# A fused vision block: the scan's step parts on ScalarE from two PSUM banks, one exponential for both halves, later transposes of y; one tap window of the filter stage loaded in two parts

### What is the reference?

```python
# layer 0, for each order k and each channel d
delta = softplus(dts + dt_proj_b)
for t in range(L):                                   # L = 4096
    dA = exp(delta[..., t, None] * A)                # A: 16 states
    h = dA * h + (delta[..., t] * u[..., t])[..., None] * B[..., t]
    y[..., t] = einsum('bkdn,bkn->bkd', h, C[..., t])
y = y + u * D
# layer 1, for each of four lengths T / frac, frac in (1, 2, 4, 8)
out = einsum('btkd,k,kde->bte', U_plus, s, Mpp) + einsum('btkd,k,kde->bte', U_minus, s, Mpm)
# U_plus, U_minus: causal convolutions of the input with 16 long filters
```

### What was edited?

Scan stage: the two parts of delta, which VectorE made from one PSUM bank (L745 and L748), are made by ScalarE (`Relu` for max(v, 0), `Abs` for |v|), half 0 from bank `p_prep` and half 1 from bank `p_b`; both products of TensorE stand at state 2 in place of states 3 and 4. The exponential runs once over both halves with scale -1, at state 6 together with the logarithm. Other steps of the preparation move by one or two states. Filter stage: window part "w" becomes "w" and "v" with a wait each, and the building of the mixing weights, two calls of `build`, becomes four shorter calls at slots 3 to 6. The semaphores of the attention stage are freed by hand.

```diff
@@ TensorE, scan stage
             def turn_b(c):
                 pe.wait_ge(s["xd_kept"], START + c.g + 1)
-                pe.wait_ge(s["b_kept"], START + c.g)
+                pe.wait_ge(s["step_max"], START + c.g * 2 + 2)
                 pe.wait_ge(s["y_added"], START + (c.g * 2 + -2))
...
-                    pe.wait_ge(s["step_abs"], START + c.g * 2 + 1)
-                pe.matmul(p_prep[:, :], m.w_dt[0:NR, DT2 * c.k + t, :], xd[0:NR, :], start=True,
+                    pe.wait_ge(s["b_kept"], START + c.g)
+                pe.matmul((p_prep, p_b)[t][:, :], m.w_dt[0:NR, DT2 * c.k + t, :], xd[0:NR, :], start=True,
                           stop=True).then_inc(s["step_mm"], 1)
...
                 if t == 0:
                     pe.wait_ge(s["y_kept"], START + c.g + 1)
+                    pe.wait_ge(s["step_max"], START + c.g * 2 + (2 if c.last else 6 if c.following else 4))
...
-                    if not c.first and n in (5, 6):
-                        turn_y(Before(c), n - 5)
+                    if not c.first and n in (6, 7):
+                        turn_y(Before(c), n - 6)
                     if nxt:
                         if n == 0:
                             project(nxt)
-                        if n in (3, 4):
-                            step_product(nxt, n - 3)
-                        if n == 8:
+                        if n == 2:
+                            step_product(nxt, 0)
+                            step_product(nxt, 1)
+                        if n == 9:
                             turn_b(nxt)
@@ ScalarE, scan stage
+            def step_parts(c):
+                if not c.first:
+                    act.wait_ge(s["decay"], START + c.q * 2 + -2 * NS)
+                act.wait_ge(s["x_turned"], START + c.g * 2)
+                for t in range(DT2):
+                    act.wait_ge(s["step_mm"], START + c.g * 2 + (t + 1))
+                    bias = m.dt_b[:, DT2 * c.k + t:DT2 * c.k + t + 1]
+                    bank = (p_prep, p_b)[t]
+                    act.activation(softplus[:, t, :], bank[:, :], ACT.Abs, bias=bias).then_inc(s["step_abs"], 1)
+                    act.activation(step[:, c.parity, t, :], bank[:, :], ACT.Relu, bias=bias).then_inc(s["step_max"], 1)
+
             def step_exp(c):
                 act.wait_ge(s["step_abs"], START + c.g * 2 + 2)
-                for t in range(DT2):
-                    bias = m.dt_b[:, DT2 * c.k + t:DT2 * c.k + t + 1]
-                    last = act.activation(softplus[:, t, :], softplus[:, t, :], ACT.Exp, bias=bias)
-                last.then_inc(s["step_exp"], 1)
+                act.activation(softplus[:, :, :], softplus[:, :, :], ACT.Exp, scale=-1.0).then_inc(s["step_exp"], 1)
...
-            preparation = {1: keep_projection, 6: step_exp, 7: step_ln, 9: keep_b}
+            preparation = {1: keep_projection, 4: step_parts, 11: keep_b}
...
-                    if n == 3 and not c.first:
+                    if n == 2 and not c.first:
                         keep_y(Before(c))
                     if nxt and n in preparation:
                         preparation[n](nxt)
-                    if nxt and n in (10, 11):
-                        keep_x(nxt, n - 10)
+                    if nxt and n == 6:
+                        step_exp(nxt)
+                        step_ln(nxt)
+                    if nxt and n in (10, 12):
+                        keep_x(nxt, n // 2 - 5)
@@ VectorE, scan stage
-            def step_bias(c, t):
-                dve.wait_ge(s["step_mm"], START + c.g * 2 + (t + 1))
...
-                dve.tensor_scalar(step[:, c.parity, t, :], p_prep[:, :], bias, 0.0, ALU.add,
-                                  ALU.max).then_inc(s["step_max"], 1)
-                dve.wait_ge(s["step_max"], START + c.g * 2 + (t + 1))
-                dve.scalar_tensor_tensor(softplus[:, t, :], step[:, c.parity, t, :], -2.0, p_prep[:, :], ALU.mult,
-                                         ALU.add).then_inc(s["step_abs"], 1)
...
-                    if n in (6, 7) and not c.first:
-                        add_y(Before(c), n - 6)
-                    if nxt and n in (4, 5):
-                        step_bias(nxt, n - 4)
+                    if n in (7, 9) and not c.first:
+                        add_y(Before(c), n // 2 - 3)
@@ attention stage
-        sem = lambda n: ctx.enter_context(nc.semaphore("t_" + n))
+        sem = lambda n: nc.alloc_semaphore("t_" + n)
...
+    nc.clear_and_free_semaphores(list(s.values()))
+    nc.all_engine_barrier()
@@ filter stage
-    "w": [(1, 256, 256), (1, 512, 512), (5, 128, 512)],
+    "w": [(1, 256, 256), (5, 128, 256)],
+    "v": [(1, 512, 512), (5, 384, 512)],
 }
...
                 load("w", k)
+                load("v", k)
...
-                    if i == 16 and v == 1:
-                        pe.wait_ge(s["in_w"], START + n * (32 * len(RUNS["w"])) + 32 * len(RUNS["w"]))
+                    if i in (16, 18) and v == 1:
+                        half = "w" if i == 16 else "v"
+                        pe.wait_ge(s["in_" + half], START + n * 64 + 64)
...
-            def build(n, k, kind):
+            def sum_weights(n, k, kind):
 
                 if kind == 0:
                     dve.wait_ge(s["m_in"], START + n * 32 + 32)
+                else:
+                    dve.wait_ge(s["mix_now"], START + n * 2 + 1)
...
+            def scale_weights(n, k, kind):
                 for r in range(1, FRACS):
...
                     if i == 2:
                         if not first:
                             add(n + -1, 3)
-                        build(n, k, 0)
+                    if i in (3, 5):
+                        sum_weights(n, k, (i - 3) // 2)
+                    if i in (4, 6):
+                        scale_weights(n, k, (i - 4) // 2)
...
-                    if i == 11:
-                        build(n, k, 1)
```

More of the change, by code:

```diff
@@ L571, in body @@
                     project(c)
-                    turn_b(c)
                     step_product(c, 0)
                     step_product(c, 1)
+                    turn_b(c)
                     turn_x(c, 0)
@@ L669, in body @@
                     keep_projection(c)
+                    step_parts(c)
                     keep_b(c)
@@ L781, in body @@
                 if c.first:
-                    step_bias(c, 0)
-                    step_bias(c, 1)
                     begin_y(0)
@@ L807, in __init__ @@
         self.g, self.q, self.first = c.g + -1, c.q + -NS, False
+        self.last, self.following = False, not c.last
         self.last = False
@@ L1206 @@
     "y": [(3, 768, 768), (3, 1024, 1024), (7, 640, 1024)],
[1 row of a table removed]
-}
-HOME = {"a": 0, "x": 0, "b": 1, "y": 1, "c": 2, "w": 2, "near": 3}
+    "w": [(1, 256, 256), (5, 128, 256)],
+    "v": [(1, 512, 512), (5, 384, 512)],
+}
+HOME = {"a": 0, "x": 0, "b": 1, "y": 1, "c": 2, "w": 2, "v": 2, "near": 3}
+BEGIN = {"v": 386}
 WIDTH = (772, 772, 772, 642)
@@ L1218, in held_in @@
         return "c"
-    return {0: "near", 1: "w", 3: "x" if g < 8 else "y"}[v]
+    return {0: "near", 1: "w" if g % 2 == 0 else "v", 3: "x" if g < 8 else "y"}[v]
 def columns(name, vector, lag):
-    at = 0
+    at = BEGIN.get(name, 0)
     for v, low, top in RUNS[name]:
@@ L1594, in load @@
             def load(name, k):
-                at, home = 0, HOME[name]
+                at, home = BEGIN.get(name, 0), HOME[name]
                 view = window[home][:, :, 0:2 * WIDTH[home]].rearrange("p z (k w) -> p z k w", k=2)
```

### What does the profiler show before the change?

One profiled execution on the slowest core, in us unless ns is written; L12 is line 12 of the kernel. 1 busy time (PEld: TensorE's weight loads), 2 busy tenths in 40 slices (PEclk: granted clock), 3 DMA queues, 4 the chain that ended last, 5 costly groups with the idle time before them and its releaser, 6 DMA issues. The chain is left out here.

```text
span 6547.8 us, 128900 instructions
## 1 busy us (share of the span) xinstructions
PE 5769.2 (88%) x41691; PEld 5133.7 (78%) x41691; DVE 4636.9 (71%) x6690; ACT 3051.9 (47%) x5802; POOL 2737.6 (42%) x1648
## 2 busy tenths in 40 slices
PE   7799999999778999999997527999999979999998
PEld 5688888888657888888885415888888878888887
DVE  2799999999618999999995653556555565555554
ACT  2688888888537887888884211111111111111110
POOL 1688898889518898988893000000000000000000
PEclk8899999999889999999998868999999989999999
DMA  2455555554414555554542135666666666667665
GB/s 92 108 136 137 135 138 134 137 136 136 124 58 121 135 137 133 140 133 131 136 135 88 32 82 144 146 149 154 151 151 138 147 163 145 142 145 149 152 150 142
DMA packets 1081548, 858.30 MB, mean 131 GB/s; under 512 B 304598, under 2 KB 987446, under 8 KB 1046966
## 3 DMA queue, kind: packets, MB, share of 16 engines
q1 hardware_dynamic: 1080566, 844.65, 52.5%
q10 hardware_dynamic: 720, 10.49, 0.4%
HBM read 811.44 MB, written 43.55 MB: 131 GB/s over the span
## 5 line engine op out<-in xcount | busy, mean ns | idle before, releaser
L714 POOL TENSOR_TENSOR read<-state,c_wide 128x1024 f32<-128x1024 f32 x1024 | 2420.4, 2380 | 367.6 <-DVE state L763 361.3
L763 DVE TENSOR_TENSOR_SCAN state<-decay,carry,p_drive 128x512 f32<-128x512 f32 x1792 | 2152.8, 1260 | 53.8 <-POOL carry L718 24.8
L648 ACT ACTIVATE decay<-step,a_neg 128x512 f32<-128x512 f32 x2048 | 1422.2, 717 | 419.4 <-DVE state L763 405.3
L1646 PE MATMUL p_y<-window,x_high 128*128 128x256 f32 x7936 | 1497.4, 286 | 0.0
L1709 ACT COPY term_blocks<-p_s 128x256 f32<-128x256 f32 x832 | 310.4, 373 | 2184.8 <-PE p_s L1646 2184.8
L1646 PEld LDWEIGHTS p_y<-window,x_high 128*128 128x128 f32 x7936 | 1246.1, 191 | 0.0
L1646 PE MATMUL p_y<-window,x_low 128*128 128x256 f32 x3968 | 1134.2, 286 | 0.0
L542 PE MATMUL p_drive<-diag_b,xu_tok 128*128 128x128 f32 x8192 | 1068.4, 284 | 50.1 <-DVE state L763 50.1
L542 PEld LDWEIGHTS p_drive<-diag_b,xu_tok 128*128 128x128 f32 x8192 | 1006.2, 199 | 112.8 <-DVE state L763 107.8
L553 PE MATMUL p_y<-ident,read 128*128 128x128 f32 x8192 | 1077.6, 275 | 9.0 <-POOL read L714 5.9
L553 PEld LDWEIGHTS p_y<-ident,read 128*128 128x128 f32 x8192 | 940.1, 143 | 11.1 <-POOL read L714 11.1
(11 more groups left out here) (245 smaller groups left out, 5358.6 us busy)
## 6 DMA issues: line engine op xcount, KB each, us to landing
c_wide<-c_scratch SPq DMA_DIRECT2D x256, 1024.0 KB, 4.7
diag_b<-diag_scratch SPq DMA_DIRECT2D x256, 512.0 KB, 4.1
window<-taps_scratch SPq DMA_DIRECT2D x448, 257.0 KB, 6.3
window<-taps_scratch SPq DMA_DIRECT2D x768, 129.0 KB, 4.6
window<-taps_scratch SPq DMA_DIRECT2D x192, 513.0 KB, 7.2
window<-taps_scratch SPq DMA_DIRECT2D x64, 385.0 KB, 6.1
gate_scratch<-gate_out SPq DMA_DIRECT2D x16, 512.0 KB, 3.1
gate_in<-gate_scratch SPq DMA_DIRECT2D x8, 1024.0 KB, 6.4
```

The costliest lines, as they stand in the source:

```text
L648: act.activation(decay[:, n % 2, t, :], step[:, c.parity, t, :], ACT.Exp, scale=m.a_neg[:, DT2 * c.k + t, n:n + 1]).then_inc(s["decay"], 1)
L714: pool.tensor_tensor(read[:, n % 4, :, :], state[:, n % 4, :, :], wide, ALU.mult).then_inc(s["read_out"], 1)
L763: dve.tensor_tensor_scan(flip(state[:, n % 4, t, :], c), flip(decay[:, n % 2, t, :], c), flip(p_drive[:, n % 2, t, :], c), 0.0 if c.start ...
L1646: last = pe.matmul(out, x[:, source, blk, :], view[:, :, at:at + P][:, :, ::-1], start=first and x is m.x_high and z == 0, stop=True, skip ...
```

### How fast was the old version?

| what | value |
|---|---|
| median of three executions | 6563.44 us |
| the profiled execution's own time | 6549.5 us |
| its span | 6547.8 us, mean granted TensorE clock 0.953 |
| scan stages | about 480 to 1740 and 1940 to 3500 us of the span |
| filter stage | about 4200 to 6510 us of the span |
| busy share of the span | PE 88%, DVE 71%, ACT 47%, POOL 42% |

### What was predicted before the run?

VectorE was taken to bound the scan stage narrowly, TensorE the filter stage; 6563 - 140 (scan) - 75 (filter) = 6348 us, range 6265 to 6440 us, chance of faster by over 0.2% 0.94.

### Did it help?

The kernel now needs 1.5% less time.

The changed kernel takes 6463.49 us (median of four, 6459.43 to 6465.88) against 6560.16 us: a ratio of 0.9852, with a 95% interval of 0.9836 to 0.9867. It is faster, by 97 us where 215 us were predicted, and 23 us above the upper end of the range.

What follows compares the result with a forecast made beforehand.

Steps and rivals of the forecast that it cites:

- VectorE sets the pace of the scan stage: Scan stage: VectorE busy 44.65 of 46.90 us a chunk, narrowly the most; the change takes 2.85 us a chunk from it.
- ScalarE's four activations: Scan stage: ScalarE gets four activations from PSUM, 2.3 us by its 579 ns copy of the same shape.
- A chunk falls from 47.0 to 44.8 us: Scan stage: new chunk at 44.8 us against about 47.0, over 64 chunks -140 us.
- ScalarE's bursts: Scan stage, states 4 and 6: with only two decay buffers, VectorE waits for a decay, some 2 us a chunk.
- lumps: Scan stage: uneven work of the other engines costs the rest between about 43 us, if everything fitted, and 44.8 us.
- waiting for the step's product: Scan stage: VectorE waited 0.75 us a chunk for this product of TensorE; the wait should mostly go.
- The wait for the logarithm: Scan stage: VectorE waited 1.4 us a chunk for ScalarE's logarithm; the wait should mostly go.
- The filter stage gives 75 us from two waits: Filter stage: TensorE is the bound; most of two waits repeating once a filter, 51.5 and 34.1 us, goes: -75 us.
- The wait for the taps: Filter stage, slot 16: TensorE waits 51.5 us in all; most goes, as the window's first part is half the bytes.
- The wait for the join: Filter stage: TensorE waits 34.1 us for VectorE's join behind the weight building; most goes with building cut and moved.
- The barrier: The new barrier, in the attention stage, costs a microsecond or two.
- Slower by bursts that stall the scans by 6 us a chunk: Scan stage: with later transposes of y delaying TensorE 2 us, a chunk is 3 us longer, about 6680 us; slower 0.04.

### Why was the prediction right in direction and wrong in size?

- **VectorE sets the pace of the scan stage and is freed of two operations a half, 2.85 us a chunk: right.** They are gone. ScalarE's four activations last 0.68 us each but start 0.57 us apart (829.26, 829.83, 830.40, 830.97 us in the trace), so they take 2.3 us of its time a chunk, as was put from a plain copy.
- **A chunk falls from 47.0 to 44.8 us, which gives 140 us: wrong; this is the step that failed most.** The chunk fell to 46.2 us. With 23 us at the starts of the two images, which the sum did not have (ScalarE now makes the two parts while VectorE is in the 8.9 us operation that begins y, so the first sum of `step` begins at 192.5 us, not at 203.7 us), the scan stage gave about 65 us. The prediction allowed some 2 us a chunk of waits for ScalarE's bursts and a little for lumps; it read what ScalarE was given, and had no term for what the edit does to the order on TensorE. The main cause of the small gain is there: at state 2 the two products of the step stand ahead of the drive of state 4 and ahead of the last sum of the old chunk's y, and the copy of y, moved one state earlier, holds ScalarE's queue for that sum, 3.4 us a chunk. VectorE waits 1.67 us for the drive and then three times 0.7 us for decays. VectorE's account of a chunk: 2.85 us of operations, 0.75 us of waiting for the step's product and 0.8 us of waiting for the logarithm went, 4.4 us; 3.0 us of new idle time before the scans (1.1 to 4.1 us) and 0.6 us in the sum of `step` came. Part of the gain that was left is TensorE's clock, for which the prediction had no term either: before, it fell in 32 of 60 chunks, which were some 0.7 us longer for it, about 21 us in all by an estimate, and in the changed kernel it does not fall. With only the two products put behind the drive and the sum the kernel's ratio went from 0.985 to 0.971, about 94 us, and the chunk to 44.46 us. That this is near the 44.8 us of the prediction is in part luck: VectorE then waits for no decay, but 1.7 us a chunk for the drive of an odd state, and its sum is 0.85 us longer than before.
- **ScalarE's bursts at states 4 and 6 would cost VectorE some 2 us a chunk in waits for decays: the waits came, the cause was another, so the size was right by luck.** They were 39 us in 1000 us of the scan stage, 1.8 us a chunk. With the copy of y alone moved back by one state, and both bursts left as they are, they were 0.6 us. ScalarE can take the bursts as long as it does not come to them late.
- **The wait for the logarithm goes, 1.4 us a chunk: 0.8 us of it went, and most of that came back.** The wait is 0.6 us now, and the sum of `step` that follows it takes 1879 ns, not 1304 ns. It starts while GpSimd is in a multiplication, and ends nearly as if it had begun only after it. Before (VectorE's and GpSimd's rows of the timeline), and after:

```profile
853.75 2.38 POOL L714 TENSOR_TENSOR read<-state,c_wide 128x1024 f32<-128x1024 f32 x1 [1.18 <-DVE state L763]
...
855.83 1.39 DVE L753 TENSOR_TENSOR step<-step,shared 128x1024 f32<-128x1024 f32 x1 [1.06 <-ACT shared L630]
...
856.08 1.19 POOL L718 COPY carry<-state 128x4 f32<-128x4 f32 x1
```

```profile
836.37 2.37 POOL L728 TENSOR_TENSOR read<-state,c_wide 128x1024 f32<-128x1024 f32 x1 [1.65 <-DVE state L764]
...
837.77 2.05 DVE L754 TENSOR_TENSOR step<-step,shared 128x1024 f32<-128x1024 f32 x1 [0.39 <-ACT shared L640]
...
838.68 1.19 POOL L732 COPY carry<-state 128x4 f32<-128x4 f32 x1
```

Before, the sum starts 0.3 us ahead of the end of GpSimd's multiplication and takes 1.39 us; after, 0.97 us ahead of it, and takes 2.05 us. Each time it ends 1.1 us behind the multiplication's end. As changed, 62 of 63 sums start under a multiplication and end 1.1 us behind its end; before, 28 of 63 did, and those that did not took 1.22 us. And GpSimd's small copy, which mostly takes 0.19 us, takes 1.19 us and ends with the sum. The Trainium skill, "SBUF — State Buffer", section "Who interferes with whom", says that a VectorE instruction with two inputs in SBUF contends with a GpSimd instruction that reads SBUF, and names an exclusive lock; these rows agree. This was read from the traces; no run was made for it alone.
- **The filter stage gives 75 us from two waits: half right.** The wait for the taps that came once a filter (51.5 us) went entirely, by the window in two parts. The wait for the join did not go, it grew from 34.1 to 48.5 us: the building of the weights in four pieces at slots 3 to 6 falls between joins that VectorE makes with next to no idle time, and TensorE waits for two of them a filter, 0.93 and 0.70 us, where it had waited for one, 1.1 us. With the window split kept and the building put back, the ratio was 0.980 and the filter stage 67 us shorter than before, against 28 us as changed. So the pieces cost 39 us in the two traces: 16 us in idle time of TensorE, 10 us in dips of its clock behind the waits, 13 us unexplained. The term failed by the pieces: the prediction took them for a gain.
- **The barrier costs a microsecond or two: the stretch that holds it is 1.5 us longer.** One trace each cannot tell this from chance.
- **Slower by bursts that stall the scans by 6 us a chunk: it did not come.** VectorE's idle time from 500 to 1500 us is 102 us over 22 chunks, 4.7 us each; it was 3.4 us.

The two misses together account for the distance: by the ratios 94 us lie in the order around state 2 and 34 us in the pieces, 128 us in all (109 and 39 us by the traces), where 118 us were missing. They were not tried in one kernel, so that they add up was not shown.

### What carries over to other kernels?

When work moves from a bounding engine to another, look at the third engine that feeds both: here two products put ahead of a drive cost 94 us, about as much as the whole change gained (97 us). An in-order queue must not be given a step whose input is made at the end of the same state; check for each moved wait what was last in front of its producer, and move the consumer or the producer's neighbours. Work cut into pieces is only hidden if there is idle time where the pieces fall; look at the timeline of that very stretch, not at the engine's busy share.

### What did the runs show of the hardware that was not expected?

- A VectorE sum of two SBUF tensors (128 x 1024, f32) takes 1.22 us alone and up to 2.57 us in the mean when it starts under GpSimd's 2.37 us multiplication, as above: 1.30 us in the mean before, 1.88 us as changed, 2.15 us with the two products moved behind the drive and the sum, 2.57 us with the copy of y one state later as well. Each microsecond by which VectorE came earlier to this sum was in part given back in it.
- Two waits of TensorE of 0.93 and 0.70 us, 1.35 us of work apart, were followed by a granted clock of 0.53 over 2.4 us in six of the 32 filters; with one wait of 1.13 us a filter (the kernel with the window split alone) the clock fell in none but the first filter and at the change of image, where the changed kernel's falls too.
- In the scan stage TensorE's clock cost time although VectorE set the pace: before, a fall that took 1.7 us of clock from a chunk made it about 0.7 us longer; with the products and the copy of y both moved, 10 chunks that lost 3.1 us of clock took 47.3 us, and 45.0 us at a full clock in the kernel with the products moved alone. The falls stand behind waits of TensorE for a scan of 1.9 to 2.4 us in both kernels. Moving work off VectorE so shortened TensorE's waits and gave back clock, some 21 us by the estimate above.
